# Bilinear sampling between two convolutions: GpSimd forms the differences of neighbouring image rows, VectorE selects a difference and scales it by the signed y offset

## The diff under test

The ring gets five planes: between UP, MID and DOWN stand FROM_UP = MID - UP and TO_DOWN = DOWN - MID. SyncE's loads write planes 0, 2 and 4. GpSimd computes both difference planes for each step by one subtraction of 128x1536 elements, after the slot's rows have landed and before ScalarE's shifted copy, which with VectorE's masked copies now works on FROM_UP, MID and TO_DOWN. VectorE picks FROM_UP or TO_DOWN, interpolates that difference in x together with MID, and multiplies it by half the signed tanh; its own subtraction in y is gone, and the product is a scalar_tensor_tensor in place of a tensor_tensor. ScalarE no longer forms the absolute half of the y tanh, but for the first and last row of an image, where it sets the sign. GpSimd's work at the seams of images is spread over the steps around them.

```diff
@@ tiles
-        UP, MID, DOWN = 0, 1, 2
-        ring = sb("ring", [P, NX, 3, G, WP])
+        UP, FROM_UP, MID, TO_DOWN, DOWN = 0, 1, 2, 3, 4
+        PLANES = 5
+        ring = sb("ring", [P, NX, PLANES, G, WP])
         near = sb("near", [P, NT, 3, G, WP])
         shift = sb("shift", [P, NT, 2, G, WP])
@@ SyncE: loads
                 landed = rows_in[slot % AHEAD]
                 for r in range(QR):
                     for g in range(G):
-                        k0 = MID if first and r == 0 and g == 0 else UP
-                        k1 = MID if last and r == QR - 1 and g == G - 1 else DOWN
-                        sp.dma_start(ring[r * C:(r + 1) * C, slot, k0:k1 + 1, g, 1:W + 1],
+                        k0 = 1 if first and r == 0 and g == 0 else 0
+                        k1 = 1 if last and r == QR - 1 and g == G - 1 else 2
+                        sp.dma_start(ring[r * C:(r + 1) * C, slot, 2 * k0:2 * k1 + 1:2, g, 1:W + 1],
                                      image_rows(b, row0 + r + QR * g + k0 - 1, k1 + 1 - k0)).then_inc(landed, 16)
@@ GpSimd
...
+            def row_steps(b, i, u):
+                slot = u % NX
+                pool.wait_ge(rows_in[u % AHEAD], uses(b, i, u, AHEAD) * ROWS_IN)
+                nc.gpsimd.tensor_tensor(ring[:, slot, FROM_UP:TO_DOWN + 1:2, :, 1:W + 1],
+                                        ring[:, slot, MID:DOWN + 1:2, :, 1:W + 1],
+                                        ring[:, slot, UP:MID + 1:2, :, 1:W + 1], ALU.subtract).then_inc(p_steps, 1)
+            def new_image(b, n):
+                pool.wait_ge(p_steps, n + 1)
+                root(b + 1, True)
+                pool.wait_ge(mean_ready, b + 1)
+                pool.wait_ge(root_done, b + 1)
+                pool.wait_ge(moved[0], (uses(b - 1, 0, 0, NU) + 1) * MOVED)
+                lay_row(beyond, 0, b * FILLS)
+                pool.wait_ge(samp_done, n - 3 + CREDIT)
+                lay_first(b, range(3))
+                pool.wait_ge(fills, b * FILLS + SLOT_5 - 3)
             root(1, False)
             pool.wait_ge(mean_ready, 1)
             pool.wait_ge(root_done, 1)
             lay_row(beyond, 0, 0)
...
+            def step(b, i, u, s, fresh):
+                n = b * STEPS + i * U + u
+                row_steps(b, i, u)
+                if s == 0 and not fresh:
+                    new_image(b, n)
...
+                if s == 5:
+                    pool.wait_ge(p_steps, n + 1)
+                    if not fresh:
+                        pool.wait_ge(dn_last[(U - 1) % NU], (uses(b - 1, ITERS - 1, U - 1, NU) + 1) * LAST)
+                    lay_row(beyond, QR - 1, b * FILLS + SLOT_5)
+                    hold(pool, "pool", fills, b * FILLS + SAMPLES_BELOW)
+                if s == STEPS - 3:
+                    pool.wait_ge(p_steps, n + 1)
+                    pool.wait_ge(samp_done, n - 3 + CREDIT)
+                    lay_row(ring[:, NX - 1, DOWN, G - 1, 1:W + 1], QR - 1, b * FILLS + SAMPLES_BELOW)
+                    pool.wait_ge(fills, b * FILLS + ROW_BELOW)
+            images(pool, step)
+            row_steps(B, 0, 0)
+            new_image(B, B * STEPS)
         @block.scalar
@@ ScalarE: left neighbours
             def lay_left(b, i, u, s):
                 n, t = b * STEPS + i * U + u, u % NT
-                act.wait_ge(rows_in[u % AHEAD], uses(b, i, u, AHEAD) * ROWS_IN)
+                act.wait_ge(p_steps, n + 1)
                 if s is not None:
                     wait_edges(act, b, s)
                 act.wait_ge(samp_done, n - 1 + CREDIT)
                 nc.scalar.activation(flat(near[:, t])[:, :, 1:G * WP],
-                                     flat(ring[:, u % NX])[:, :, 0:G * WP - 1], ACT.Copy).then_inc(left_done, 1)
+                                     flat(ring[:, u % NX, FROM_UP:TO_DOWN + 1])[:, :, 0:G * WP - 1], ACT.Copy).then_inc(left_done, 1)
             def scale_offsets(images):
@@ ScalarE: pick and size
                     nc.scalar.activation(pick[:, t, k, :, 1 + lo:1 + hi], p_off[k][:, :, lo:hi], ACT.Relu,
                                          bias=bias[:, k:k + 1], scale=-0.5).then_inc(edge_seq if edge else pick_done[k], 1)
                     nc.scalar.activation(shift[:, t, k, :, 1:W + 1], p_off[k][:, :, 0:W], ACT.Tanh,
-                                         bias=bias[:, k:k + 1], scale=-0.5).then_inc(tanh_done[k], 1)
+                                         bias=bias[:, k:k + 1], scale=-0.5).then_inc(edge_seq if edge else tanh_done[k], 1)
                     if edge:
-                        act.wait_ge(edge_seq, b * 2 + (1 if s == 0 else 2))
-                        r, g, right = (0, 0, 1.0) if s == 0 else (QR - 1, G - 1, 0.0)
-                        nc.scalar.activation(pick[r * C:(r + 1) * C, t, 1, g, 1:W + 1], ones[r * C:(r + 1) * C, 0:W],
-                                             ACT.Copy, scale=right).then_inc(pick_done[1], 1)
-                for k in range(2):
-                    act.wait_ge(tanh_done[k], n + 1 + CREDIT)
-                    nc.scalar.activation(shift[:, t, k, :, 1:W + 1], shift[:, t, k, :, 1:W + 1], ACT.Abs,
-                                         scale=0.5).then_inc(size_done[k], 1)
+                        act.wait_ge(edge_seq, b * 5 + (2 if s == 0 else 4))
+                        r, g, below = (0, 0, 1.0) if s == 0 else (QR - 1, G - 1, 0.0)
+                        part = slice(r * C, (r + 1) * C)
+                        nc.scalar.activation(pick[part, t, 1, g, 1:W + 1], ones[part, 0:W],
+                                             ACT.Copy, scale=below).then_inc(pick_done[1], 1)
+                        by = shift[part, t, 1, g, 1:W + 1]
+                        nc.scalar.activation(by, by, ACT.Abs).then_inc(tanh_done[1] if s == 0 else edge_seq, 1)
+                        if s != 0:
+                            act.wait_ge(edge_seq, b * 5 + 5)
+                            nc.scalar.activation(by, by, ACT.Copy, scale=-1.0).then_inc(tanh_done[1], 1)
+                act.wait_ge(tanh_done[0], n + 1 + CREDIT)
+                nc.scalar.activation(shift[:, t, 0, :, 1:W + 1], shift[:, t, 0, :, 1:W + 1], ACT.Abs,
+                                     scale=0.5).then_inc(size_done, 1)
                 if s is None:
                     chunk_stats(b + 1, q, u % NS, b * (CHUNKS // NS) + (i - 1) * (U // NS) + u // NS + 1)
                 if s == STEPS - 1:
@@ VectorE: y terms
-            def y_diff(n, u):
-                t = u % NT
-                dve.wait_ge(v_xlerp, n + 1)
-                nc.vector.tensor_tensor(line(near[:, t, 0]), line(near[:, t, 0]), line(near[:, t, 1]),
-                                        ALU.subtract).then_inc(v_ydiff, 1)
             def y_prod(n, u):
                 t = u % NT
-                dve.wait_ge(size_done[1], n + 1)
-                dve.wait_ge(v_ydiff, n + 1)
-                nc.vector.tensor_tensor(line(near[:, t, 0]), line(shift[:, t, 1]), line(near[:, t, 0]),
-                                        ALU.mult).then_inc(v_yprod, 1)
+                dve.wait_ge(tanh_done[1], n + 1 + CREDIT)
+                dve.wait_ge(v_xlerp, n + 1)
+                nc.vector.scalar_tensor_tensor(line(near[:, t, 0]), line(shift[:, t, 1]), 0.5, line(near[:, t, 0]),
+                                               ALU.mult, ALU.mult).then_inc(v_yprod, 1)
             def y_lerp(n, b, i, u):
                 t, z = u % NT, u % NU
@@ VectorE: one step
                 nc.vector.copy_predicated(
                     flat(near[:, t])[:, :, 0:G * WP - 1],
                     flat(pick[:, t, 0:1]).bitcast(u32)[:, :, 0:G * WP - 1].broadcast_to([P, 3, G * WP - 1]),
-                    flat(ring[:, a])[:, :, 1:G * WP]).then_inc(v_near, 1)
-                if before:
-                    y_diff(n - 1, u - 1)
+                    flat(ring[:, a, FROM_UP:TO_DOWN + 1])[:, :, 1:G * WP]).then_inc(v_near, 1)
                 hold(dve, "dve", v_near, n + 1)
                 hold(dve, "dve", pick_done[1], n + 1)
-                nc.vector.copy_predicated(ring[:, a, UP, :, 1:W + 1], pick[:, t, 1, :, 1:W + 1].bitcast(u32),
-                                          ring[:, a, DOWN, :, 1:W + 1]).then_inc(v_centre, 1)
+                nc.vector.copy_predicated(ring[:, a, FROM_UP, :, 1:W + 1], pick[:, t, 1, :, 1:W + 1].bitcast(u32),
+                                          ring[:, a, TO_DOWN, :, 1:W + 1]).then_inc(v_centre, 1)
                 nc.vector.copy_predicated(near[:, t, 0, :, 1:W + 1], pick[:, t, 1, :, 1:W + 1].bitcast(u32),
                                           near[:, t, 2, :, 1:W + 1]).then_inc(v_corner, 1)
                 if before:
                     y_prod(n - 1, u - 1)
-                base, pair = flat(ring[:, a, UP:MID + 1]), flat(near[:, t, 0:2])
+                base, pair = flat(ring[:, a, FROM_UP:MID + 1]), flat(near[:, t, 0:2])
                 dve.wait_ge(v_centre, n + 1)
                 dve.wait_ge(v_corner, n + 1)
```

(40 more changed lines are left out.)

## The computation

```python
xn  = group_norm(x, G=16)
off = (sigmoid(conv2d(xn, w_off, b_off)) - 0.5) * 2.0        # -1 .. 1, an x and a y offset per pixel and channel
ix, iy = reflect(col - offx/2, ...), reflect(row - offy/2, ...)   # so at most half a pixel away
v00, v01, v10, v11 = the four pixels of xn around (iy, ix)
sampled = v00*(1-wy)*(1-wx) + v01*(1-wy)*wx + v10*wy*(1-wx) + v11*wy*wx
out = x + conv2d(sampled, w_dcn, b_dcn)                      # both convolutions 3x3
```

## The kernel as it stood

| | |
|---|---|
| measured, median of 3 | 5438.11 us (5430.02 to 5448.48) |
| profiled execution, its own time | 5386.36 us |
| its span | 5384.5 us |
| VectorE busy | 5108.9 us (95%) |
| TensorE matmul busy | 4700.4 us (87%) |
| ScalarE busy | 3445.7 us (64%) |
| GpSimd busy | 246.4 us (5%), 111 instructions |
| mean granted TensorE clock | 0.969 |

### One profiled run, no edit

How to read it: one execution, slowest core, us unless ns; L and a number is a source line. 1 busy time by engine, 2 the same in 40 slices (tenths; PEclk the granted TensorE clock), 3 DMA queues, 4 the chain that set the end, 5 groups by cost and what they waited for, 6 DMA issues and landing times.

```text
span 5384.5 us, 93779 instructions
## 1 busy us (share of the span) xinstructions
PE 4700.4 (87%) x27996; PEld 2164.6 (40%) x27996; DVE 5108.9 (95%) x4012; ACT 3445.7 (64%) x4253; POOL 246.4 (5%) x111
## 2 busy tenths in 40 slices
PE   4888898889888898888888888888888888888887
PEld 2344343434444444344443344343444444443433
DVE  8999999999999999999999999999999999999998
ACT  6666656666566665666656666566655766566664
POOL 1000020000100002000010001100010000100001
PEclk9999999999999999999999999999999999999999
DMA  7889878888698977889778887788877898788886
GB/s 234 202 207 213 189 177 213 210 208 204 172 215 208 218 188 176 201 212 215 193 180 205 212 210 192 183 211 213 209 188 190 209 217 212 176 199 207 211 212 169
DMA packets 678175, 1084.88 MB, mean 201 GB/s; under 512 B 118208, under 2 KB 562592, under 8 KB 677792
## 3 DMA queue, kind: packets, MB, share of 16 engines
q1 hardware_dynamic: 636320, 929.92, 73.2%
q10 hardware_dynamic: 41472, 151.01, 9.8%
HBM read 625.91 MB, written 150.99 MB: 144 GB/s over the span
## 4 chain that ended last, share of the span: by engine, by line
PE 41%; issue 21%; DVE 14%; SPq 11%; DMA 7%; ACT 3%; POOL 1%; DVEq 1%; POOLq 0%; ACTq 0%
PE p_off L529 26%; PE p_out L529 15%; DMA samp_dn<-samp 7%; DVE near L701 4%; DVE near L712 3%; SPq L243 3%; DVE samp L689 2%; DVE near L726 2%; ACT near L405 1%; ACT pick L477 1%; SPq L292 1%; SPq L290 1%; SPq L304 1%; SPq L291 1%; SPq L285 1%
## 5 line engine op out<-in xcount | busy, mean ns | idle before, releaser
L529 PE MATMUL p_off<-ring,wt 128*64 128x384 f32 x18432 | 3060.7, 487 | 28.9 <-issue 21.9
L529 PE MATMUL p_out<-samp_up,wt 128*64 128x384 f32 x4608 | 1693.5, 520 | 587.6 <-DMA samp_dn<-samp 390.6
L529 PEld LDWEIGHTS p_off<-ring,wt 128*64 128x64 f32 x18432 | 1423.2, 137 | 1590.2 <-issue 1381.0
L529 PE MATMUL p_out<-samp_dn,wt 128*64 128x384 f32 x4608 | 1697.7, 521 | 0.0
L477 ACT ACTIVATE pick<-p_off,bias 128x764 f32<-128x764 f32 (+1 forms) x768 | 688.8, 897 | 1060.7 <-PE p_off L529 1060.6
L405 ACT ACTIVATE near<-ring 128x2313 f32<-128x2313 f32 x385 | 822.2, 2136 | 744.5 <-DVE samp L689 743.4
L529 PEld LDWEIGHTS p_out<-samp_up,wt 128*64 128x64 f32 x4608 | 640.5, 145 | 1544.0 <-issue 1378.3
L701 DVE COPY_PREDICATED near<-pick,ring 128x2313 f32<-128x2313 uint32 x384 | 1058.2, 2756 | 165.5 <-ACT pick L477 163.7
L479 ACT ACTIVATE shift<-p_off,bias 128x768 f32<-128x768 f32 x768 | 686.7, 894 | 0.0
L735 DVE TENSOR_TENSOR near<-ring,near 128x1544 f32<-128x1544 f32 x384 | 677.9, 1765 | 0.1
L721 DVE TENSOR_TENSOR near<-near,ring 128x1544 f32<-128x1544 f32 x384 | 676.6, 1762 | 0.1
(11 more groups left out here) (48 smaller groups left out, 590.2 us busy)
## 6 DMA issues: line engine op xcount, KB each, us to landing
ring<-in_x SPq DMA_DIRECT2D x3079, 144.0 KB, 3.8
out<-res SPq DMA_DIRECT2D x1536, 96.0 KB, 3.2
stat_in<-in_x ACTq DMA_DIRECT2D x288, 512.0 KB, 4.7
samp_up<-samp SPq DMA_DIRECT2D x384, 289.5 KB, 3.9
samp_dn<-samp SPq DMA_DIRECT2D x384, 289.5 KB, 4.7
samp_up<-samp SPq DMA_DIRECT2D x760, 48.2 KB, 4.6
samp_dn<-samp SPq DMA_DIRECT2D x760, 48.2 KB, 4.7
ring<-in_x SPq DMA_DIRECT2D x36, 512.0 KB, 4.8
```

What stands on the lines that cost most here:

```text
L529: mm = nc.tensor.matmul(dst[half * HALF:(half + 1) * HALF, g, 0:W], wt[:, conv_no, dx, :], src[:, g, dx:dx + W], start=(dx == 0), stop=(dx ...
```

## Expected

VectorE, busy for 95% of the span, was taken to set the time; -0.8 us saved and 2.33 us of hold give +1.53 us a step, +588 us over 384 steps, so 6026 us, range 5780 to 6340.

## On the chip

Run time went up by 13.6%.

| | before | after |
|---|---|---|
| median | 5434.07 us (5384.70 to 5448.48, 4 runs) | 6162.24 us (6160.17 to 6176.64, 4 runs) |
| ratio, 95% interval | | 1.1364 (1.129 to 1.1438) |
| span of the profiled execution | 5384.5 us | 6174.8 us |
| VectorE busy | 5108.9 us | 5830.0 us |

What follows compares the result with a forecast made beforehand.

Steps and rivals of the forecast that it cites:

- That the hold lasts as long as GpSimd's instruction: GpSimd's subtraction beside VectorE: each blocks the other for its whole length, estimated at 3.26 us for 1536 elements.
- Where GpSimd gets in: Beside L658, VectorE's only PSUM-reading instruction of a step: next comes due 0.93 us later, held 2.33 us; behind L701, 3.26 us.
- What the removed subtraction gives: VectorE's step without its 955 ns subtraction: -0.90 us with the product's new price, about -0.8 us after the added wait.
- a pause of 0.1 us (a guess): VectorE's next masked copy waits for the first, a wait the subtraction used to fill; gives back about 0.1 us.
- a slightly dearer product: VectorE's 957 ns product becomes a scalar_tensor_tensor, taken at the 1014 ns of the other one.
- The sum: Per step on VectorE: -0.8 + 2.33 = +1.53 us, over 384 steps +588 us, so 6026 us.
- The way to the other side: GpSimd's subtraction much quicker per element, mostly beside L658 and in VectorE's idle time: about 5190 us; chance of faster 0.06.

## Afterwards

### Why the prediction was right in its direction, and wrong in both terms of its sum

**The main cause.** The change is slower because GpSimd's subtraction and VectorE's two-input instructions exclude each other: while GpSimd's runs, a VectorE instruction with two inputs in SBUF is held, by up to 3.27 us. The same subtraction, put beside the kernel before on a scratch tile that nobody waits for, took it from 5400 to 6207 us (ratio 1.1508), more than the change itself (1.1364). With GpSimd writing for 2.8 us a step into the same planes but reading nothing, the changed kernel took 5365 us (0.9938), and with no GpSimd work in the steps 5370 us (0.9956). The Trainium skill says so too, in "SBUF — State Buffer", section "Who interferes with whom": a VectorE instruction with two SBUF inputs contends with a GpSimd instruction that reads SBUF, not with one that only writes. The runs here agree on both halves: 3.26 us of hold for a reading instruction, none for a writing one. They do not part the reading from the rest of what makes a subtraction another instruction than a fill.

**That the hold lasts as long as GpSimd's instruction: right.** The prediction said that each engine blocks the other for the whole length of its instruction, and scaled a fill of 386 elements that took 0.82 us to 3.26 us for the 1536 elements. A full hold is 3.26 us in the trace (an instruction of 0.95 us took 4.21), and with half of the elements 1.64 us. The table in section 3.1 of the Trainium skill's "GPSIMD Engine Reference" has 4497 ns for 2048 elements of an fp32 tensor_tensor; scaled to 1536 that is an estimate of 3.37 us. The shortest subtraction in this trace, which met no long VectorE instruction, took 3.44 us by its record; where one met a VectorE instruction, it held it for 3.26 us.

**Where GpSimd gets in: the first term that was mis-sized.** The prediction let every subtraction begin beside the one VectorE instruction that reads PSUM, which hides 0.93 us of it, and so put the hold at 2.33 us a step. It came from a single scene before the change: a fill was passed over at the ends of seven VectorE instructions, until that one came.

In the changed kernel the subtraction seldom waited like that. When it got in can be worked out from the end of its record, which comes about 3.4 us later: 3.26 us of hold, and the 0.13 us by which VectorE goes on before that end. By that, 359 of the 385 subtractions got in at the end of whichever VectorE instruction was running when they were issued, 7 met VectorE idle, and only 19 were passed over. So what decided was when the rows had landed. In 156 of 384 steps the subtraction ran beside the instruction that reads PSUM (in 140 it had been issued during the one just ahead) and held the next for 2.05 us in the mean; in 204 it was exposed in full, for 3.27 us; in 24 it met a masked copy, for 1.59 us. All that VectorE's instructions took beyond their undisturbed durations sums to 1070 us in the changed kernel and 58 us before, so the mean is (1070 - 58) / 384 = 2.64 us a step, 0.31 us more than predicted.

**What the removed subtraction gives: the second.** The prediction took -0.8 us a step, the 955 ns of VectorE's subtraction less a pause of 0.1 us (a guess) and less a slightly dearer product. The masked copy behind it must wait until the one ahead of it is done, and the subtraction had stood between the two. The three, before the change:

```profile
1986.68 2.74 DVE L701 COPY_PREDICATED near<-pick,ring 128x2313 f32<-128x2313 uint32 x1
1989.31 0.95 DVE L671 TENSOR_TENSOR near<-near 128x772 f32<-128x772 f32 x1
1990.18 1.03 DVE L710 COPY_PREDICATED ring<-pick,ring 128x768 f32<-128x768 uint32 x1
```

and the two that are left:

```profile
2306.99 2.74 DVE L739 COPY_PREDICATED near<-pick,ring 128x2313 f32<-128x2313 uint32 x1
...
2310.00 1.04 DVE L746 COPY_PREDICATED ring<-pick,ring 128x768 f32<-128x768 uint32 x1 [0.26 <-DVE near L739]
```

From the start of the one masked copy to the start of the other it was 3.50 us and is 3.01: the saving is 0.49 us. Neighbours overlap by about 0.1 us when neither waits, so the subtraction had moved the next start by only 0.87 us (1989.31 to 1990.18); without it the first copy's own overlap of 0.11 us is gone, and 0.26 us of pause comes in. Over 384 steps that is 188 us, not 307. These are steps without other waits. The scalar_tensor_tensor cost nothing more: undisturbed it takes 0.95 us, as the tensor_tensor did.

**The sum.** Holds of 1012 us less 188 us are 824 us; the two profiled executions differ by 790, and the rest is a little less waiting: apart from the new pause (0.26 us in 384 steps, 100 us) VectorE idled 245 us, against 276 before. So the lower clock that TensorE was granted (0.897 in the mean, 0.969 before) did not lengthen the kernel by way of VectorE's waits. The forecast of 588 us lacked 0.31 us a step in either term. It came out at 6026 us against 6162 measured, on the right side and within the range.

**The way to the other side did not exist.** The prediction gave 5190 us for a change whose holds were hidden. Its own -0.8 us a step would be 307 us, so 5131 us; it does not say what the other 59 us were. With no holds at all, and GpSimd doing nothing in the steps, the kernel took 5370 us, only 0.4% less than before. Of the 188 us of room in VectorE's own sequence some 30 arrive. The rest turned into waiting: VectorE's idle time was 276 us before and 565 us with the write-only fills (about 50 us of that is the pause behind the masked copy). What the engines waited for in that run (us in total, times, longest):

```profile
DVE near L741 <- ACT pick L519: 223.1, 122, 7.2
DVE ring L748 <- ACT pick L519: 181.2, 188, 1.1
DVE ring L748 <- DVE near L741: 47.8, 181, 0.3
```

```profile
ACT pick L519 <- PE p_off L576: 1077.7, 544, 6.7
ACT near L447 <- DVE samp L729: 974.6, 382, 8.1
PE p_out L576 <- DMA samp_dn<-samp: 338.8, 170, 9.8
```

ScalarE's masks are late, TensorE's offset maps before them, and TensorE at times stands for the copied samples. After such a stop it was slow for a while: in that run TensorE stopped for over 2 us 148 times, and the clock granted in the 4 us behind such a stop was 0.61 of full speed in the median. One of them:

```profile
2316.44 0.59 PE L576 MATMUL p_out<-samp_up,wt 128*64 128x384 f32 x1 [2.58 <-DMA samp_dn<-samp]
...
2317.47 0.84 PE L576 MATMUL p_out<-samp_up,wt 128*64 128x384 f32 x1
...
2320.43 0.49 PE L576 MATMUL p_out<-samp_up,wt 128*64 128x384 f32 x1
```

and its granted clock in two stretches (length, busy us, clock, DMA share, GB/s):

```profile
2302.00:2314.00 12.00, 11.85 (x72) 1.00 0.83 224
2316.00:2320.00 4.00, 3.56 (x12) 0.60 0.99 227
```

It stopped for 2.58 us; then a matmul took 0.84 us in place of 0.49, and the clock granted was 0.60 of 2.4 GHz over four microseconds, so for most of them the level of 1.2 GHz. At full clock a step's matmuls fill about 11.8 us (the second convolution of one step from 2302.01 to 2305.92, and 7.93 us for the offset maps), and VectorE's own sequence without the subtraction and without waits is 13.02 - 0.49 = 12.5 us (13.02 us is the start-to-start distance of the masked copies before), so little slack is left for either. That this loop sets the time once VectorE is quicker is read from the waits. Its test was weak: with SyncE issuing the stores after the copies of samples the time fell by 28 us, under the 60 expected, and it brought the copies forward by only 0.12 us in the mean. Which part of the loop costs most stays open.

### What to carry to other kernels

Where VectorE sets the time and its instructions read two SBUF operands, a GpSimd instruction that reads SBUF is not free work beside it: charge its whole length to VectorE (here 2.13 ns for each element of a partition, against 1.14 on VectorE itself), less only what runs beside a VectorE instruction with an operand in PSUM or in its idle time. Credit a removed instruction with the distance between the starts of its neighbours before and after, not with its duration: where it stood between a producer and its reader, as here, only 0.49 of 0.95 us was saved. And before a saving on the busiest engine is multiplied by the steps, look how far the next engine is from its own limit; here TensorE's 11.8 us in a step of 14 left VectorE's saving of 0.49 us nearly without effect.

### What the runs showed of the hardware that was not expected

- An instruction of GpSimd that has been issued does not always get its turn at the next end of a VectorE instruction. Before the change a fill was passed over at the ends of seven in a row and took 9.37 us. The changed kernel's subtraction got in at the next end, or at once where VectorE was idle, in 366 of 385 cases (counted in the trace). The same subtraction on a scratch tile beside the kernel before got in so, or at once beside the instruction that reads PSUM, in 236 of 385; in 149 it was passed over by one to four, and in 146 of these it got in when the instruction that reads PSUM came. What decides it wasn't found.
- Two fills of 128x1536 on GpSimd took 1.38 us each in all 384 steps (0.90 ns an element) and neither waited for VectorE nor held it, in the changed kernel with these fills in place of the subtraction.
- VectorE's scalar_tensor_tensor with two SBUF operands is as fast as the tensor_tensor (0.95 us for 772 elements); the 1014 ns of the one taken as its price belong to an instruction that reads PSUM.
